# Attention: statistics and expert sums one batch sooner, turning in front of the second scores, queries in front of the fourth

## The diff under test

On VectorE the statistics of a batch (and the expert sums in L2) leave the middle of the step and stand at its end, for batch b+3, so that they are made one step sooner; one set ahead of the first step makes batch 0's. `dve_xn` moves up, ahead of the second unit's maximum; `x_low` moves ahead of the third's; `q_low` ahead of the third unit's sums. On TensorE the turning of g stands in front of the second scores, and the first attend and the queries of g in front of the fourth. ScalarE and GpSimd are reordered to match, and the gathers run one batch further ahead. VectorE's steps are written out in all three layers, where L1 and L3 had a loop.

```diff
--- before.py
+++ after.py
@@ -1073,6 +1073,8 @@
                     turn(b, 0)
                 if exists(b - 1):
                     project(b - 1)
+                if exists(g):
+                    turn_x(g, p)
                 if exists(f):
                     scores(f, q, 1)
                 if exists(b):
@@ -1083,17 +1085,15 @@
                     scores(f, q, 2)
                 if exists(b):
                     turn(b, 2)
+                if exists(b):
+                    attend(b, p, 0)
                 if exists(g):
-                    turn_x(g, p)
-                if exists(b):
-                    attend(b, p, 0)
+                    queries(g)
                 if exists(f):
                     scores(f, q, 3)
                 if exists(b):
                     turn(b, 3)
                     turn_tail(b, 1)
-                if exists(g):
-                    queries(g)
                 if exists(b):
                     attend(b, p, 1)
 
@@ -1196,6 +1196,13 @@
                                                ALU.mult, ALU.add).then_inc(combined, 1)
                 apart(v, c, combined, upto(b, CH))
 
+            def prepare(b, p):
+
+                if exists(b):
+                    if combines:
+                        combine(b, p)
+                    norm.dve_stats(v, b, p)
+
             def step(b, p):
                 e, f, q, g = b - 1, b + 1, 1 - p, b + 2
                 if exists(e):
@@ -1205,9 +1212,7 @@
                 if exists(b):
                     sums(b, p, 3)
                 if exists(g):
-                    if combines:
-                        combine(g, p)
-                    norm.dve_stats(v, g, p)
+                    norm.dve_xn(v, g, p, lambda v: v.wait_ge(norm.turned, upto(b, 1)))
                 if exists(f):
                     max_shift(f, q, 1)
                 if exists(e):
@@ -1217,32 +1222,29 @@
                 if exists(f):
                     sums(f, q, 0)
                 if exists(g):
-                    norm.dve_xn(v, g, p, lambda v: v.wait_ge(norm.turned, upto(b, 1)))
+                    x_low(g)
                 if exists(f):
                     max_shift(f, q, 2)
                     keep_tail(f, q)
                     sums(f, q, 1)
-                if exists(g):
-                    x_low(g)
+                if exists(b):
+                    o_low(b, 0)
                 if exists(f):
                     max_shift(f, q, 3)
-                if exists(b):
-                    o_low(b, 0)
-                if exists(f):
-                    sums(f, q, 2)
                 if exists(g):
                     q_low(g, p)
-
+                if exists(f):
+                    sums(f, q, 2)
+                prepare(b + 3, q)
+
+            prepare(0, 0)
             keys_low(0, KC)
             step(-LEAD, 0)
             for i in range(2):
                 v.memset(v64[:, i, :, :], 0.0).then_inc(v64_zero, 1)
             keys_low(KC, NW)
-            if combines:
-                for b in range(1 - LEAD, B + TAIL):
-                    step(b, b % 2)
-            else:
-                batches(v, step, LEAD - 1, TAIL)
+            for b in range(1 - LEAD, B + TAIL):
+                step(b, b % 2)
 
         @block.scalar
         def _(a):
@@ -1313,23 +1315,20 @@
                 if exists(b):
                     keep(b, "unit1")
                     keep(b, "tail0")
-                if exists(f):
-                    exps(f, q, 1)
-                    place_values(f, q)
-                if exists(b):
-                    keep(b, "unit2")
                 if exists(g):
                     a.wait_ge(norm.turned, upto(g, 1))
                     if second(g, 1):
                         a.wait_ge(q_banked, upto(f, 1))
                     a.activation(xt[0][:, :, :], c.ps[:, F_BANK, :].rearrange("p (k s) -> p k s", k=KC), ACT.Copy).then_inc(xt_hi_done, 1)
+                if exists(f):
+                    exps(f, q, 1)
+                    place_values(f, q)
+                if exists(b):
+                    keep(b, "unit2")
                 if exists(b):
                     keep_o(b, 0)
                 if exists(f):
                     exps(f, q, 2)
-                if exists(b):
-                    keep(b, "unit3")
-                    keep(b, "tail1")
                 if exists(g):
                     a.wait_ge(q_banked, upto(g, 1))
                     if second(g):
@@ -1337,6 +1336,9 @@
                     for m in range(KC):
                         a.activation(qt[0][:, p, m, :], c.ps[:, F_BANK, m * S:(m + 1) * S], ACT.Identity,
                                      bias=bias_col[:, 0, m:m + 1]).then_inc(qt_hi_done, 1)
+                if exists(b):
+                    keep(b, "unit3")
+                    keep(b, "tail1")
                 if exists(f):
                     exps(f, q, 3)
 
@@ -1391,32 +1393,33 @@
 
             def step(b, p):
                 f, q, g = b + 1, 1 - p, b + 2
-                if exists(b):
-                    scale(b, p, 3)
                 if exists(g):
                     norm.pool_rstd(g_, g, p)
+                if exists(b):
+                    scale(b, p, 3)
                 if exists(f):
                     scale(f, q, 0)
                 if combines:
-                    gather(b + 3, 0)
+                    gather(b + 4, 0)
                 if exists(g):
                     diag(g, p)
                 if combines:
-                    gather(b + 3, 1)
+                    gather(b + 4, 1)
                 if exists(f):
                     scale(f, q, 1)
                 if combines:
-                    gather(b + 3, 2)
+                    gather(b + 4, 2)
                 if exists(g):
                     repeat(g, p)
                 if combines:
-                    gather(b + 3, 3)
+                    gather(b + 4, 3)
                 if exists(f):
                     scale(f, q, 2)
 
             if combines:
-                for i in range(CH):
-                    gather(0, i)
+                for b in range(2):
+                    for i in range(CH):
+                        gather(b, i)
                 for b in range(-LEAD, B + TAIL):
                     step(b, b % 2)
             else:
```

More of the change, by code:

```diff
@@ L1224, in step @@
                     sums(f, q, 1)
-                if exists(g):
-                    x_low(g)
-                if exists(f):
-                    max_shift(f, q, 3)
                 if exists(b):
@@ L1231, in step @@
                 if exists(f):
-                    sums(f, q, 2)
+                    max_shift(f, q, 3)
                 if exists(g):
                     q_low(g, p)
+                if exists(f):
+                    sums(f, q, 2)
+                prepare(b + 3, q)
+            prepare(0, 0)
             keys_low(0, KC)
@@ L1315, in step @@
                     keep(b, "tail0")
+                if exists(g):
+                    a.wait_ge(norm.turned, upto(g, 1))
+                    if second(g, 1):
+                        a.wait_ge(q_banked, upto(f, 1))
+                    a.activation(xt[0][:, :, :], c.ps[:, F_BANK, :].rearrange("p (k s) -> p k s", k=KC), ACT.Copy).then_inc(xt_hi_done, 1)
                 if exists(f):
@@ L1320, in step @@
                     keep(b, "unit2")
[L1321 to L1325, removed]
                 if exists(b):
@@ L1393, in step @@
                 f, q, g = b + 1, 1 - p, b + 2
+                if exists(g):
+                    norm.pool_rstd(g_, g, p)
                 if exists(b):
                     scale(b, p, 3)
-                if exists(g):
-                    norm.pool_rstd(g_, g, p)
                 if exists(f):
```

## The program it belongs to

```python
x = x + L1_xattn(layernorm(x), ctx, ctx, ...)     # L1: this code
x = x + L1_ffn(layernorm(x), ...)                 # top-2 of 8 experts and a shared one
x = x + L2_xattn(layernorm(x), ctx, ctx, mask, ...)   # L2: this code, with a mask
x = x + L2_ffn(...)
x = x + L3_xattn(layernorm(x), ctx, ctx, ...)     # L3: this code

def xattn(xq, xk, xv):                            # 16 heads of 16
    Q, K, V = (t @ W + b for each)                # split into heads
    scores = einsum('bhld,bhsd->bhls', Q, K) / sqrt(16)
    attn = softmax(scores)
    return einsum('bhls,bhsd->bhld', attn, V) @ Wo + bo
```

## Baseline

| | before |
|---|---|
| median of 3 runs (lowest to highest) | 2257.06 us (2256.56 to 2262.11) |
| profiled execution, its span | 2258.25 us, 2256.5 us |
| busy share of the span: PE, DVE, ACT, POOL | 79%, 74%, 50%, 43% |
| L1, 620 to 740 us: busy us of PE, DVE, ACT, POOL in 120 | 106.46, 111.79, 80.84, 73.98; granted clock 1.00 |
| L2, 1140 to 1380 us: the same in 240 | 193.87, 204.17, 126.37, 173.09; granted clock 0.95 |
| L3, 1800 to 1990 us: the same in 190 | 168.19, 177.49, 129.14, 118.77; granted clock 1.00 |
| L2, first maximum of one batch to that of the next | 19.1 us (1242.12 to 1395.17 in 8 batches) |
| L2, the four operations of the expert sums of one batch | 2.53 us |
| one unit of scores, its start to VectorE's maximum: L1, L2 | 0.73 us (694.45 to 695.18), 1.11 us (1241.01 to 1242.12) |
| L2, 1140 to 1380 us: VectorE's waits for scores, for ScalarE's high queries, for gathered rows | 21.3, 4.4, 3.6 us |

### Its profile

How to read it: one execution, slowest core, us unless ns; L and a number is a source line. 1 busy time by engine, 2 the same in 40 slices (tenths; PEclk the granted TensorE clock), 3 DMA queues, 4 the chain that set the end, 5 groups by cost and what they waited for, 6 DMA issues and landing times. The chain is left out here.

```text
span 2256.5 us, 41638 instructions
## 1 busy us (share of the span) xinstructions
PE 1785.9 (79%) x12330; PEld 1476.5 (65%) x12330; DVE 1662.7 (74%) x3870; ACT 1137.7 (50%) x2912; POOL 974.2 (43%) x1161
## 2 busy tenths in 40 slices
PE   3999476766988879788587888278888688888999
PEld 1777465654666679688355555178887566657998
DVE  1555799985999868544588888467777599977776
ACT  1333477773666644355355555233333366665555
POOL 0000132322665547300477775467776366642221
PEclk8999689996999989999699999689999899998999
DMA  5000980002000012344200000000000100000000
GB/s 177 1 0 0 335 313 0 0 0 70 1 0 0 0 57 76 104 150 141 74 28 28 27 27 15 19 1 0 0 0 1 38 1 0 0 0 11 19 23 24
DMA packets 90076, 99.42 MB, mean 44 GB/s; under 512 B 6177, under 2 KB 85109, under 8 KB 89973
## 3 DMA queue, kind: packets, MB, share of 16 engines
q1 hardware_dynamic: 83829, 81.38, 10.9%
q0 software_dynamic: 6144, 16.79, 2.3%
HBM read 39.95 MB, written 58.20 MB: 43 GB/s over the span
## 5 line engine op out<-in xcount | busy, mean ns | idle before, releaser
L1379 POOL TENSOR_TENSOR L_prob<-L_raw,L_inv 128x512 f32<-128x512 f32 x192 | 206.2, 1074 | 233.2 <-DVE L_inv L1177 232.6
L1293 ACT ACTIVATE L_pt<-ps 128x512 f32<-128x512 f32 x192 | 114.7, 597 | 150.4 <-PE ps L1014 146.1
L1160 DVE TENSOR_REDUCE L_neg_max<-ps 128x8 f32<-128x616 f32 x192 | 152.4, 794 | 46.7 <-PE ps L998 46.2
L84 PE MATMUL ps<-L3f_xt_hi,L3f_w_hi 128*128 128x256 f32 x512 | 149.4, 292 | 5.5 <-DVE L3f_w_lo L1436 5.5
L2208 ACT ACTIVATE L3f_act<-ps,expert_b 128x256 f32<-128x256 f32 x256 | 107.3, 470 | 91.3 <-PE ps L84 91.3
L1270 ACT ACTIVATE L_raw<-ps,L_neg_max 128x77 f32<-128x77 f32 x384 | 118.6, 337 | 55.6 <-DVE L_neg_max L1160 55.3
L84 PE MATMUL ps<-L3f_xt_lo,L3f_w_hi 128*128 128x256 f32 x512 | 145.5, 284 | 0.0
L84 PE MATMUL ps<-L3f_xt_hi,L3f_w_lo 128*128 128x256 f32 x512 | 145.4, 284 | 0.0
L1390 POOL DMA_INDIRECT w_ffn<-slots,slot_at x64 | 64.3, 1004 | 163.1 <-POOLq L135 152.3
L1014 PE MATMUL ps<-ident,L_prob 128*128 128x128 f32 x768 | 129.0, 292 | 2.5 <-ACT L_pt L1296 2.5
L768 POOL TENSOR_TENSOR L0f_hq<-L0f_h_magic,L0f_magic 128x1024 bf16<-128x1024 f32 x32 | 60.6, 1893 | 143.6 <-ACT L0f_h_magic L715 143.6
(11 more groups left out here) (395 smaller groups left out, 6411.5 us busy)
## 6 DMA issues: line engine op xcount, KB each, us to landing
slots<-zero_rows SPq DMA_DIRECT2D x6, 5760.0 KB, 35.8
w_ffn<-slots SPq DMA_DIRECT2D x39, 256.0 KB, 2.7
slots<-w_ffn SPq DMA_DIRECT2D x39, 256.0 KB, 2.2
x_resid<-in_x SPq DMA_DIRECT2D x1, 4096.0 KB, 17.1
out_x<-x_resid SPq DMA_DIRECT2D x16, 256.0 KB, 2.1
w_ffn<-in_w_t SPq DMA_DIRECT2D x2, 1024.0 KB, 8.9
w_ffn<-in_expert_w SPq DMA_DIRECT2D x2, 1024.0 KB, 6.4
ctx_t<-in_ctx_t SPq DMA_DIRECT2D x1, 1232.0 KB, 5.5
```

What stands on the lines that cost most here:

```text
L84: last = pe.matmul(out, lhs[a], rhs[b], start=start and i == 0, stop=stop and i == 2)
L1160: v.tensor_reduce(nm, sc, X_AXIS, ALU.max, negate=True).then_inc(maxed, 1)
L1293: a.activation(pt[:, m, :, t * P:(t + 1) * P], c.ps[:, PT_BANK + n % 2, :].rearrange("p (i s) -> p i s", i=NP), ACT.Copy).then_inc(pt_done, 1)
L1379: g_.tensor_tensor(prob[:, n, 0:HC * C64].rearrange("p (h s) -> p h s", s=C64), src[:, :, 0:C64], by.broadcast_to([P, HC, C64]), ALU.mult)
```

## Timing with the edit

New time over old: 1.0705, so slower.

| | before | after |
|---|---|---|
| median (lowest to highest) | 2257.1 us (2256.56 to 2262.11) | 2416.0 us (2414.86 to 2423.53) |
| ratio, 95% interval | | 1.0705 [1.0688, 1.0723] |
| span of the profiled execution | 2256.5 us | 2421.7 us |
| first maximum of the first batch to that of the last: L1, L2, L3 | 225.8, 284.3, 222.9 us | 282.7, 341.6, 279.5 us |

The change makes the kernel 159 us slower. The three attention layers take 56.9, 57.3 and 56.5 us more in the traces, 171 us together. The rest of the span is 5.5 us shorter. The two spans differ by 165 us and not by 159, as the profiled execution of the kernel after was its slowest of four (2423.53 us).

What follows compares the result with a forecast made beforehand. It took VectorE to set the pace before, and a TensorE-VectorE ring to set the period after. About 14 full batches a layer, 14 x (3.4 + 3.4 + 3.2) = 140 us more, gave 2397 us, range 2335 to 2440.

Steps and rivals of the forecast that it cites:

- VectorE had almost nothing to win: Attention layers: VectorE busy 93% in L1, 85% in L2; reordering wins little over 0.3 us a batch in L1/L3, about 2 in L2.
- The rival that the early statistics hold the projection back: Follow-up rival, no chance given: early statistics and sums delay TensorE's projection in L2; 2380 us or more with them alone.
- The ring as the sum of two parts: Attention layers: TensorE and VectorE stretches follow one another, so a batch takes about 18.6 us in L1, where it was 15.25.
- TensorE's part: TensorE from the turning to the fourth scores: 9.1 us, and 10.2 in L2 with three longer masked scores.
- The size in L1 and L3: L1 and L3: each of about 14 full batches takes 3.4 us more.
- VectorE's part: VectorE from the fourth scores through normalising to the next turning: 9.5 us, and 12.0 in L2 with expert sums of 2.53.
- 0.1 for the signal: Attention layers: 0.1 us added to the two engines' stretches in each batch's period.
- The size in L2: L2: a batch takes 22.3 us against 19.1, 3.2 more, in about 14 full batches.
- The granted clock: TensorE: a lower granted clock in its longer idle time could add some; no size given.

## Afterwards

### Why the forecast of slower by about 140 us was right, and where it was off

**The cause.** The change makes TensorE and VectorE wait for each other in a ring. The turning of batch g stands in front of the second scores of batch f on TensorE, and VectorE normalises g directly before it takes their maximum. The queries stand in front of the fourth scores, and everything from the fourth maximum to the next normalising stands behind those on VectorE. At the full clock a batch of L1 took 17.93 us, 9.04 of them on TensorE from the turning to the fourth maximum and 8.89 on VectorE from there to the next turning, where a batch had taken 14.8 to 15.3. The lower clock is not needed for this loss. VectorE's idle time in front of the maxima rose from 46.7 to 233.4 us, while its busy time stayed (1662.7 and 1666.5).

**VectorE had almost nothing to win.** The forecast said that VectorE sets the pace, busy 93% of the time in L1, and that no work is removed. That step held. With the statistics and expert sums early and everything else as before the kernel took 2254.97 us, 0.9981 of before [0.9965, 0.9997]. That kernel kept TensorE's longest wait in L2 (up to 3.4 us a batch, for the low half of the attended values), and L2 took only 5.5 us more in its trace. The rival that the early statistics hold the projection back falls with it.

**The ring as the sum of two parts.** The forecast took the period as TensorE's part plus VectorE's. This is shown too. With the turning put back the kernel took 2338.25 us, with the queries put back 2362.16, with the first attend taken out of TensorE's part 2382.95, against 2416.0 for the whole change. All have the same work. Twelve more matmuls a batch on TensorE, outside the ring, left it at 2422.17, with overlapping intervals.

**The size in L1 and L3.** The forecast gave them 3.4 us a batch more; at the full clock it was 2.9. VectorE's part was forecast at 9.5 us and measured 8.9, and TensorE's was right (9.1 and 9.0). The forecast also compared with one batch of 15.25 us, where the average was 15.0. Its terms of 9.1, 9.5 and 0.1 for the signal add up to 18.7, not the 18.6 it gives.

**The size in L2.** The forecast gave a ring of 22.3 us, and a batch of the kernel after with the ring at the full clock took 22.16. That nearness is in part luck: TensorE's part was 9.85 us for 10.2, VectorE's 12.31 for 12.0. VectorE's held expert sums of 3.32 us where the forecast took 2.53 from the kernel before; the sums were longer where they ran beside more of GpSimd's work. The increase was too small, 3.2 us against 4.1, as the forecast set the ring against an average of 19.1 us that already held batches at a lower clock; at the full clock a batch before took 18.06.

**The granted clock.** It stood in the forecast as a possible addition without a size. The ring alone gives 14 x (2.9 + 2.9 + 4.1) = 139 us at the full clock. That this is so close to the 140 us of the forecast is luck: 0.5 us a batch too much in L1 and in L3 made up for 0.9 too little in L2. The layers took 171 us more in the traces, so by subtraction some 32 us go to more time at the lower clock. Nearly all of it lies in L1 and L3, where a batch took 20.7 us at 0.84 and 17.9 at 1.00; in L2 both kernels lose to it. The rest of the kernel took 5.5 us less, and the profiled execution of the kernel after was the slowest of four, by which the 171 us come down to the measured 159. In a batch of L2 TensorE stood idle for 3.6 us and worked at 0.50 right behind it. The Trainium skill, "TensorE: Matmul & The Clock Gate", section "What's actually happening", says that the default state is throttled and that activity releases the throttle; the trace agrees, with 0.50 after the idle stretch and 1.00 in five batches of L2 once 36 added matmuls filled it. The split rests on a subtraction; no kernel of this study held the full clock throughout.

**What stays open.** With the first attend taken out of the ring, half of the batches of L2 still took 23.9 us at 0.79, the same as with it. The lower clock then covered more of TensorE's part, but what fixes the distance at that value was not settled. That the expert sums take longer beside GpSimd's work is read from many batches of several kernels; no run changed it alone.

### What to carry to other kernels

When engines work through fixed orders, follow the order of each engine from one batch to the next and look for a closed ring: its length is the period, however much slack each single wait seems to have. Moving an operation earlier on one engine puts everything behind it later; if its producer sits just before the consumer of what now stands behind it, both engines stop in turn. The longest wait in the list is not the one to remove if its end frees nothing that anybody waits for; here L2 with one of up to 3.4 us took only 0.4 us a batch more (5.5 in 14), and three waits of 0.99 to 1.38 us went with 2.9 us a batch. Moving an operation can change its own length too: the expert sums went from 2.53 to as much as 3.3 us when they came to run beside other work of GpSimd.

### What the runs showed of the hardware

Short idle times on TensorE were followed by the lower granted clock. In the kernel with twelve matmuls added the clock was 1.00 in an idle stretch of 2.6 us, and 0.61 and then 0.50 in the ten microseconds behind it. In L1 of the kernel after, TensorE waited 1.0 us, did the projection in 1.9 us, waited 2.0 us and worked for 1.2 us, all at 1.00, and then had 0.51 for 3.1 us (start and end; us, PE busy, its instructions, granted clock, DMA share, GB/s):

```profile
713.84:715.70 1.86, 1.86 (x14) 1.00 0.01 4
715.70:717.70 2.00, 0.07 (x2) 1.00 0.00 0
717.70:718.90 1.20, 1.20 (x10) 1.00 0.00 0
718.90:722.00 3.10, 2.84 (x11) 0.51 0.00 0
```

Added work whose result is not used can shorten a stretch: 36 matmuls a batch in L2 added 4.3 us of work, the clock rose from 0.79 to between 0.86 and 1.00, and L2 took 333.0 us instead of 341.6 in the traces. The whole kernel was not clearly faster (2413.09 us against 2416.0).

A shorter ring can be worth nothing at the lower clock: without the first attend in it a batch of L2 took 20.13 us at 0.92, but 23.90 at 0.79, as with it (23.88).

The same four operations of VectorE, the expert sums of a batch, took 2.0 us where GpSimd issued a gather and copied beside them, 2.53 where it spent 1.7 us on its division of exponentials, and 3.2 to 3.3 where it did that division and issued a gather.
